# Attention output of six group pairs normalised after a trip through DRAM instead of on TensorE and VectorE

## What was changed

For pairs 0 to 5 of the eight, GpSimd writes the saved bank to DRAM (`send_out`), reads back the sums as a 128 x 32 tile and the outputs as 64 rows, VectorE takes one reciprocal of the tile, GpSimd writes it to DRAM and reads it back repeated over the head's 8 rows (`repeat_rec`), and multiplies (`scale_out`), which leaves the transposed form that the product with Wo reads. TensorE's transposes of these pairs, both ways, and VectorE's multiplies and copies for them are gone; the pairs 6 and 7 stay as they were. GpSimd's chains for pairs 0 and 1 stand between its gate work, and the clearing of the routed rows comes after the third `send_out`.

```diff
+    SENT = NG // 2 - 2
...
+        o_rows, rec_rows = (attn[:, k].rearrange("p q t -> p (q t)") for k in range(2))
+        den = attn[:, 2, 0, 0:G * 2 * T // P]
...
-                if j == 1 and g > 0 and g % 2 == 0:
-                    next_slot(("out", g // 2 - 1))
+                if j == 1 and g == 2 * (SENT + 1):
+                    next_slot(("out", SENT))
...
+            def send_out(pair):
+                half = slice(P // 2 * (pair % 2), P // 2 * (pair % 2 + 1))
+                by_row = o_dram[pair].rearrange("(i r) t -> i r t", r=P // G)[:, 0:WIDE].rearrange(
+                    "i (e r) t -> e i r t", e=2)
+                pool.wait_ge(o_saved, pair + 1)
+                pool.dma_start(o_dram[pair], osb[:]).then_inc(o_out, 16)
+                pool.wait_ge(o_out, 16 * (pair + 1))
+                for e in range(2):
+                    pool.dma_start(den[e * P // 2:(e + 1) * P // 2, :],
+                                   by_row[e, :, HD].rearrange("i (c t) -> i c t", c=P // G // 2)).then_inc(den_in, 16)
+                for e in range(2):
+                    pool.dma_start(o_rows[half][e * G * HD:(e + 1) * G * HD], by_row[e, :, 0:HD]).then_inc(rec_in, 16)
+            def repeat_rec(pair):
+                half = slice(P // 2 * (pair % 2), P // 2 * (pair % 2 + 1))
+                pool.wait_ge(rec_done, pair + 1)
+                pool.dma_start(rec_dram[pair].rearrange("e i t -> (e i t)").rearrange("(p t) -> p t", p=P),
+                               den[:]).then_inc(rec_out, 16)
+                pool.wait_ge(rec_out, 16 * (pair + 1))
+                pool.dma_start(rec_rows[half], rec_dram[pair].rearrange("e i t -> (e i) t").unsqueeze(1).to_broadcast(
+                    [2 * G, HD, T])).then_inc(rec_in, 16)
+            def scale_out(pair):
+                half = slice(P // 2 * (pair % 2), P // 2 * (pair % 2 + 1))
+                pool.wait_ge(rec_in, 16 * 3 * (pair + 1))
+                nc.gpsimd.tensor_tensor(attnT[pair // 2][half], o_rows[half], rec_rows[half],
+                                        ALU.mult).then_inc(aT_by_pool, 1)
+                pool.wait_ge(aT_by_pool, pair + 1)
+            send_out(0)
             pool.wait_ge(rows_in, 16)
...
+                if m == 0:
+                    repeat_rec(0)
+            scale_out(0)
+            send_out(1)
             pool.wait_ge(wo_in, 32)
...
+            repeat_rec(1)
             nc.gpsimd.memset(zeros_row[:], 0.0).then_inc(zeros_done, 1)
             pool.wait_ge(zeros_done, 1)
+            scale_out(1)
...
+            send_out(2)
             pool.dma_start(routed_dram.rearrange("(p e) d -> p e d", p=P),
                            zeros_row[:].unsqueeze(1).to_broadcast([P, E, D + TAGS])).then_inc(routed_zero, 16)
+            for pair in range(2, SENT):
+                if pair > 2:
+                    send_out(pair)
+                repeat_rec(pair)
+                scale_out(pair)
...
                 act.wait_ge(pv_done, 2 * TB * (pair + 1))
+                if 0 < pair <= SENT:
+                    act.wait_ge(o_out, 16 * pair)
                 nc.scalar.copy(osb[:], o_bank[:]).then_inc(o_saved, 1)
...
-                    if j == 1 and g > 0 and g % 2 == 0:
-                        norm(g // 2 - 1, max_pair[slot_no_of["out", g // 2 - 1] % 2][:, 0, :])
+                    if j == 1 and g == 2 * (SENT + 1):
+                        norm(SENT, max_pair[slot_no_of["out", SENT] % 2][:, 0, :])
+                    if j == 1 and g % 2 == 1 and 0 < g // 2 <= SENT:
+                        dve.wait_ge(den_in, 32 * (g // 2))
+                        nc.vector.reciprocal(den[:], den[:]).then_inc(rec_done, 1)
...
-            for c in range(DC):
-                dve.wait_ge(aT_done, c + 1)
-                nc.vector.tensor_copy(attnT[c], bank[c][:]).then_inc(aT_by_dve, 1)
...
-            dve.wait_ge(aT_done, 3)
-            nc.vector.tensor_copy(attnT[2], bank[1][:]).then_inc(aT_by_dve, 1)
...
-                    for c in range(DC):
-                        transpose_attn(c, c)
                 elif piece == 1:
                     pe.wait_ge(wo_scaled, B)
-                    pe.wait_ge(aT_by_dve, DC)
+                    pe.wait_ge(aT_by_pool, 2 * DC)
                     wo_product(0, 3)
...
-                    transpose_attn(2, 1)
                 elif piece == 4:
-                    pe.wait_ge(aT_by_dve, DC + 1)
                     transpose_h2(0)
...
-                    if j == 1 and g > 0 and g % 2 == 0:
-                        n = slot_no_of["out", g // 2 - 1]
-                        pe.wait_ge(o_saved, g // 2)
+                    if j == 1 and g == 2 * (SENT + 1):
+                        n = slot_no_of["out", SENT]
+                        pe.wait_ge(o_saved, SENT + 1)
                         pe.wait_ge(slot_taken, n - 1)
                         transpose_o(max_pair[n % 2][:, 0, :]).then_inc(slot_filled, 1)
...
             pe.wait_ge(tile_taken, exps_taken_to(NG - 1, TB - 1))
+            pe.wait_ge(aT_by_pool, SENT)
             wo_half(2, X1_BANKS[0], 0)
```

More of the change, by code:

```diff
@@ L59, in adaln_attention_moe_kernel @@
     x1_dram = nc.dram_tensor("x1_scratch", (S, D), F32, kind="Internal").ap()
+    o_dram = nc.dram_tensor("o_scratch", (SENT, P, T), F32, kind="Internal").ap()
+    rec_dram = nc.dram_tensor("rec_scratch", (SENT, 2, G, T), F32, kind="Internal").ap()
     with ExitStack() as ctx:
@@ L245, in adaln_attention_moe_kernel @@
         w_in = [sem(f"w_in{k}") for k in range(2)]
-        aT_done, aT_by_dve, aT_by_act, wo_done = map(
-            sem, ("aT_done", "aT_by_dve", "aT_by_act", "wo_done"))
+        aT_done, aT_by_pool, aT_by_act, wo_done = map(
+            sem, ("aT_done", "aT_by_pool", "aT_by_act", "wo_done"))
+        o_out, den_in, rec_done, rec_out, rec_in = map(
+            sem, ("o_out", "den_in", "rec_done", "rec_out", "rec_in"))
         var2_done, rstd2_done, h2_done, h2T_done, h2T_by_dve, h2T_by_act = map(
@@ L661, in _ @@
             gate_exps(0)
-            act.wait_ge(aT_done, 4)
+            act.wait_ge(aT_done, 1)
             nc.scalar.copy(attnT[3], bank[0][:]).then_inc(aT_by_act, 1)
@@ L796, in norm @@
                 nc.vector.reciprocal(rden[:], dens).then_inc(rden_done, 1)
-                dve.wait_ge(rden_done, pair + 1)
+                dve.wait_ge(rden_done, pair + 1 - SENT)
                 for e in range(2):
@@ L1208, in first_batch @@
                 if piece == 0:
-                    pe.wait_ge(slot_taken, slot_no_of["out", NG // 2 - 2] + 1)
+                    pe.wait_ge(slot_taken, slot_no_of["out", SENT] + 1)
                     pe.wait_ge(cols_in, 16)
```

## What the kernel has to compute

```python
mod = (silu(c) @ wmod)                      # sa, ca, ga, sb, cb, gb per batch
h = layernorm(x) * (1 + ca) + sa
Q, K, V = rope(h @ Wq.T + bq), rope(h @ Wk.T + bk), h @ Wv.T + bv   # 32 q heads, 8 kv heads, head size 8
w = softmax(Q @ K.T / sqrt(8))
x = x + ga * ((w @ V) @ Wo.T + bo)
h = layernorm(x) * (1 + cb) + sb
# top-1 gate over 8 experts, capacity 128 tokens each, gelu MLP 256 -> 1024 -> 256
x = x + gb * moe(h)
```

## Where the time went without the edit

| what | value |
|---|---|
| time, median of 3 | 330.25 us |
| the profiled execution | 328.26 us, span 326.5 us |
| PE busy | 303.2 us (93%) |
| DVE busy | 229.2 us (70%) |
| ACT busy | 165.5 us (51%) |
| POOL busy | 98.1 us (30%) |
| exp of one tile on ACT (L648) | 604 ns mean, x256 |
| two maxima on DVE (L774) | 1219 ns mean of one, x128 |
| 100 to 120 us | PE 19.93, DVE 18.56, ACT 16.24, POOL 2.76 us busy of 20 |

### Profiler output for the unedited kernel

The page is one execution under the profiler, slowest core; times in us unless marked ns, Lnnn a source line. Parts: engine busy times, 40 slices in busy tenths (PEclk is TensorE's granted clock), DMA queues, the critical chain, the costliest instruction groups (busy, mean ns, idle before and its releaser), DMA issues.

```text
span 326.5 us, 4736 instructions
## 1 busy us (share of the span) xinstructions
PE 303.2 (93%) x1743; PEld 160.0 (49%) x1743; DVE 229.2 (70%) x369; ACT 165.5 (51%) x320; POOL 98.1 (30%) x100
## 2 busy tenths in 40 slices
PE   7689887999999999999999999999987799999991
PEld 4342343333334334334343343345455599999990
DVE  6845889899999989999999899724657513223321
ACT  1013314678777887887878878874510022111110
POOL 6470769438995000000000000000005743222231
PEclk9799997899999999999999999999997999999997
DMA  7707625676445743354335422401204159000100
GB/s 225 270 11 231 189 68 149 242 259 183 141 129 185 217 145 81 135 179 139 93 129 179 142 82 89 132 2 47 84 0 162 58 143 318 30 31 32 32 29 27
DMA packets 25408, 40.95 MB, mean 125 GB/s; under 512 B 3429, under 2 KB 17029, under 8 KB 25258
## 3 DMA queue, kind: packets, MB, share of 16 engines
q1 hardware_dynamic: 23098, 33.70, 32.8%
q0 software_dynamic: 2288, 6.96, 6.6%
HBM read 30.28 MB, written 10.53 MB: 125 GB/s over the span
## 4 chain that ended last, share of the span: by engine, by line
PE 82%; DVE 12%; issue 2%; ACT 2%; POOL 1%; POOLq 0%; DVEq 0%; ACTq 0%
PE bank L1114 20%; PE bank L1140 18%; PE max_pair L1103 10%; PE max_pair L1365 9%; PE bank L1380 8%; DVE sb_negmax L774 5%; PE bank L1026 2%; PE max_pair L1161 1%; PE bank L1326 1%; DVE sb_probs L720 1%; PE bank L1034 1%; PE max_pair L1188 1%; PE max_pair L1147 1%; PE max_pair L997 1%; PE bank L1042 1%
## 5 line engine op out<-in xcount | busy, mean ns | idle before, releaser
L774 DVE TENSOR_REDUCE sb_negmax<-max_pair 128x2 f32<-128x1024 f32 x128 | 150.5, 1219 | 14.7 <-PE max_pair L1103 14.6
L648 ACT ACTIVATE sb_probs<-bank 128x512 f32<-128x512 f32 x256 | 134.0, 604 | 37.0 <-PE bank L1114 36.6
L1114 PE MATMUL bank<-sb_qx,sb_kx 64*128 64x512 f32 x256 | 88.6, 473 | 0.9 <-ACT sb_probs L648 0.9
L1114 PEld LDWEIGHTS bank<-sb_qx,sb_kx 64*128 64x128 f32 x256 | 36.0, 187 | 69.6 <-ACT sb_probs L648 62.4
L1140 PE MATMUL bank<-sb_probs,sb_vx 128*18 128x512 f32 x512 | 68.3, 605 | 0.5
L1103 PE MATMUL max_pair<-sb_kx,sb_qx 62*128 62x512 f32 x256 | 57.1, 437 | 2.7 <-DVE sb_negmax L774 2.6
L525 POOL TENSOR_TENSOR sb_rstd<-sb_rstd,sb_minus_half 128x4 f32<-128x4 f32 x2 | 2.1, 1028 | 142.1 <-DVE sb_rstd L715 142.1
L1103 PEld LDWEIGHTS max_pair<-sb_kx,sb_qx 62*128 62x128 f32 x256 | 25.1, 188 | 16.8 <-DVE sb_negmax L774 9.9
L676 ACT ACTIVATE sb_late<-max_pair 128x512 f32<-128x512 f32 x16 | 9.6, 597 | 41.1 <-PE max_pair L1365 41.1
L1365 PE MATMUL max_pair<-sb_attn,sb_experts 128*128 128x128 f32 x256 | 29.8, 275 | 0.6 <-DVE sb_attn L951 0.6
L1365 PEld LDWEIGHTS max_pair<-sb_attn,sb_experts 128*128 128x128 f32 x256 | 29.5, 192 | 1.0 <-issue 0.7
(11 more groups left out here) (169 smaller groups left out, 276.3 us busy)
## 6 DMA issues: line engine op xcount, KB each, us to landing
sb_experts<-w_in SPq DMA_DIRECT2D x16, 1024.0 KB, 5.5
sb_qx<-qx_scratch SPq DMA_DIRECT2D x32, 128.0 KB, 2.3
sb_kx<-kx_scratch SPq DMA_DIRECT2D x32, 64.0 KB, 2.1
qx_scratch<-sb_experts POOLq DMA_DIRECT2D x3, 512.0 KB, 5.1
routed_scratch<-sb_experts POOLq DMA_DIRECT2D x1, 1040.0 KB, 6.8
sb_probs<-routed_scratch SPq DMA_DIRECT2D x8, 130.0 KB, 2.5
sb_x<-x_in SPq DMA_DIRECT2D x2, 512.0 KB, 4.7
sb_experts<-wmod_in SPq DMA_DIRECT2D x1, 1024.0 KB, 8.1
```

The source lines that it names most:

```text
L648: nc.scalar.activation(probs[:, j % 2, i, :], exp_bank[n % 3][:], ACT.Exp, scale=SCALE).then_inc(tile_taken, 1)
L774: nc.vector.tensor_reduce(negmax[:, g % 2, :, i, j], max_pair[n % 2][:], AX_X, ALU.max, negate=True).then_inc(slot_taken, 1)
L1114: nc.tensor.matmul(exp_bank[n % 3][:], kx[rows_h, g % SLOTS, j * P:(j + 1) * P].bitcast(F32R), qx[rows_h, g % SLOTS, i // HALVES, :].bitca ...
```

## Forecast, written ahead of the run

The TensorE-VectorE alternation over maxima slots was taken to bound ordinary groups. Gains 3.8 - 0.6 + 1.2 = 4.4 us, the trip hidden, gave 325.8 us, range 323.5 to 329.5 for 8 times in 10.

## Timing with the edit

The kernel now needs 2.3% more time.

The changed kernel took 337.65 us (median of four runs, 337.20 to 338.39) beside 330.41 us before: a ratio of 1.0228, with a 95% interval from 1.0186 to 1.0270. It is slower, and the time lies outside the range that was given. The profiled execution took 337.20 us, its span is 335.5 us (326.5 before).

What follows compares the result with a forecast made beforehand.

Steps and rivals of the forecast that it cites:

- A pair costs 0.63 us of the loop, six pairs 3.8 us: TensorE-VectorE alternation: maxima 3.35 us apart in group 4, 2.72 in pairless group 5; six even groups gain 3.8 us.
- The reciprocal nearly fits into VectorE's idle time; 0.6 us was charged for six: Odd groups: a 128 x 32 reciprocal of 0.36 us meets 0.37 us idle; 0 to 0.2 us charged each.
- Groups 14 and 15 lose twelve transposes, 1.2 us: Last two groups, without maxima: transposes back hold TensorE 1.09 and 0.60 us; 0.65 and 0.55 taken as gain.
- The trip hides; 11 us are there and 8 to 9 needed; GpSimd is idle from 103 us on, so its other work can come later: DRAM trip, saved bank (about 104 us) to reciprocal (about 115.5): costs nothing; GpSimd's gates and residual adds can wait.
- The strongest way to the other side: transfers land behind the weight loads, 2 us late in each of six groups, 338 us: Late sums stall VectorE and the maxima, 12 us lost against 4.4 gained; slower by over 1% was given 0.13.

## Afterwards

### Why the prediction was wrong

The prediction was 325.8 us, from 4.4 us of gain; measured were 337.65. The main cause is GpSimd's order. Attention runs in 16 groups, two to a pair, and each of six pairs makes a trip: GpSimd sends the saved bank (outputs and softmax sums) to DRAM and reads it back, VectorE takes the reciprocals of the sums, GpSimd sends these out, reads them back repeated, and multiplies. GpSimd does everything in one row, and the trips were put into that row together with 26.5 us of other work (two gates of 7.9 us each, 2.6 us of scaling, 8.1 us of adds). The bank of the third pair lay ready at 123.72 us and was sent at 136.40. VectorE, whose next maxima stand behind the reciprocal of that pair, waited 7.81 us in group 7; TensorE idled 6.62 us and ran at half the clock until about 152 us. That group took 19.72 us where it took 10.60 before. With the same trips, the other work cut into pieces between a pair's send and its repeat, and the clearing of the routed rows (1 MB) behind all of them, the group took 10.60 us and the kernel 328.91, beside 329.98 for the kernel before; this is called the spread order below. The clearing is not what kept the bank: with nothing but the clearing moved behind the last pair, the wait was still 7.49 us and the kernel took 338.12. The spread order with the clearing in its old place was not tried.

Step by step:

- *A pair costs 0.63 us of the loop, six pairs 3.8 us.* The mechanism is right, the size was too large. An even group fell from 11.21 to 10.74 us, 0.47, or 2.8 us for six. The forecast let even groups shrink to the length of odd ones (10.60). They stay 0.14 us longer even with the trips left out altogether. ScalarE's copy of the bank, 0.58 us, still stands in them and is the likely reason; that was not tried.
- *The reciprocal nearly fits into VectorE's idle time; 0.6 us was charged for six.* It fits whole, and the charge was too high: odd groups took 10.59 to 10.62 us where GpSimd's work was spread, 10.59 to 10.61 with the trips and their reciprocals left out (groups 7 to 13), and 10.57 to 10.61 before (groups 5 to 13).
- *Groups 14 and 15 lose twelve transposes, 1.2 us.* Right: 25.22 us became 24.15, 1.1 less.
- *The trip hides; 11 us are there and 8 to 9 needed; GpSimd is idle from 103 us on, so its other work can come later.* This is the step that failed. The trip itself was sized well: from the send at 136.40 to the reciprocal at 143.90 went 7.5 us. The Trainium skill's page "DMA: Bandwidth & Descriptors", section "Anatomy of one DMA — SWDGE (gpsimd) path", gives about 2.0 us plus bytes over 436 GB/s for a transfer that GpSimd issues, an estimate of 2.6 us for the 256 KB of the bank; the trace agrees with 2.57 us for this one. What was not sized is how much of GpSimd's row a trip takes. The trip of the fourth pair, undisturbed, held it from 155.16 to 177.21 us, and of these 22.05 us only 7.33 were waiting for VectorE. So a trip needs 14.7 of every 21.3 us in which a pair comes round (13.7 to 14.0 in the two pairs behind it), and about 7 are free. The second gate, 7.9 us in one piece, and then the scaling and the adds, 10.8 us, do not fit into that, and what is late in one pair delays the next: the second pair's bank, saved at 101.31, left at 108.64, 7.3 us late, and the third pair's 12.7 us late. In the spread order no piece behind the first gate was longer than 4.9 us. Idle time that was one block of over 100 us before had become gaps of about 7.
- *The strongest way to the other side: transfers land behind the weight loads, 2 us late in each of six groups, 338 us.* The time came out, the mechanism did not, so the match is luck. One group lost 9.1 us and another about 1, rather than six groups 2 each, and the bank left late rather than landed late.
- *Missing from the sum: the end of the program.* GpSimd's closing drain went from 2.6 to 6.0 us with 42 more transfers. In the kernel before, 42 tiny transfers alone made it 6.0 us and the kernel 1.2% slower (0.4 to 1.9%).

With the wait gone, the gain of 2.8 + 1.1 us less 3.4 us of drain leaves 0.5 us. The spread order agrees with that within its interval: a ratio of 0.9958 (0.9919 to 0.9998), or 0.1 to 2.7 us less than the kernel before.

Moving the long piece moved the wait and did not remove it. With the scaling and the adds moved behind the third send, the wait in group 7 was gone, but group 9 took 19.77 us and the kernel 341.57. There two delays met: the third pair's reciprocals left 7.0 us late behind the adds, and then directly behind the clearing, where GpSimd waited 5.70 us for them to land. So the clearing adds to a wait without being its cause in the changed kernel: there the same transfer waited 3.65 us behind it, and 1.44 us with the clearing moved behind the last pair. The Trainium skill's page "DMA: Bandwidth & Descriptors", section "Issuing engines are not separate DMA queues", has transfers share 16 engines and interleave whoever issues them. The trace agrees as far as the sharing goes: 16 KB waited longer while 1 MB was on its way.

### What to carry to other kernels

Before work is given to an engine that looks idle, add up how much of each round its new chain occupies, waits for transfers included, and see whether its other pieces fit into what is left, one by one; a total of idle time does not show that. Put pieces between the issue of a transfer and the wait for it. And count the transfers that GpSimd issues: each was paid again at the end here, with about 83 ns.

### What the hardware showed that was not expected

GpSimd's drain at the end of the program cost about 83 ns for each transfer that it issued: 2605 ns for 31, 6030 and 6035 ns for 73, whatever their size. Nothing covers it in these traces, as it begins after the last store has landed.

The wait of TensorE cost more than its length: the granted clock fell within 6.62 us of idle time, and by the means of the windows from 141 to 153 us it was at half for about 10 us, some 7 of them with work on the engine. Once it also fell with no idle time of TensorE in the rows: in the profiled execution of the spread order, behind sixteen products of 128x8 (230.54 to 232.49 us), it stood at 0.50 from 234 to 236 us, and the eight value products from 233.38 took 1.90 us in place of 1.05.

Small casts of VectorE in SBUF stretched while GpSimd multiplied. With the scaling and the adds moved behind the third send, the cast at 154.97 us took 1.22 us in place of 0.17, and ended with GpSimd's product from 154.84 to 156.14. In the changed kernel the one at 89.67 us took 0.66 and ended with a product from 89.01 to 90.30. The Trainium skill's page "SBUF — State Buffer", section "SBUF: two separate sides", says that the two engines share a pair of ports and that one may hold it for a whole instruction. These rows agree.
